# A bitonic sort of edge keys on VectorE: lanes sorted upwards, with steps over only the filled columns, and the lane's sign multiplied in ahead of stage eleven

## The chip, the cores and the metric

One core of one Trainium2 chip runs the whole program. The metric is the device time of one execution in microseconds; three runs are taken and their median is given. One further execution is recorded by the hardware profiler; all rows below are from it.

The engines are called as the profile calls them: PE is TensorE, DVE is VectorE, ACT is ScalarE, POOL is GpSimd, SP is SyncE. An engine works through its own instructions in order and waits for the others by semaphores.

## The reference, cut to what matters

The reference is four layers of a graph network over 12,500 nodes with 64 features and 200,000 edges. The edges come sorted by destination. Each layer normalises the features and gathers and sums over edges:

```python
edge_index = jnp.stack([src, dst])
h = jnp.maximum(_layernorm(x, axis=-1), 0.0)
x = x + _L0_gnn_ref(edge_index, edge_type_9, h, L0_gnn_weights, L0_gnn_biases)
h = jnp.maximum(_layernorm(x, axis=-1), 0.0)
x = x + _L1_gnn_ref(h, src, dst, L1_gnn_W, L1_gnn_b, L1_gnn_gamma, L1_gnn_beta)
h = jnp.maximum(_layernorm(x, axis=-1), 0.0)
x = x + _L2_gnn_ref(h, edge_index)
h = jnp.maximum(_layernorm(x, axis=-1), 0.0)
x = x + _L3_gnn_ref(h, edge_index, edge_attr_32, L3_gnn_We, L3_gnn_be, L3_gnn_W1, L3_gnn_b1, L3_gnn_W2, L3_gnn_b2)
return x
...
def _L2_gnn_ref(x, edge_index):
    dst, src = (edge_index[0], edge_index[1])
    msgs = x[src]
    return jax.ops.segment_sum(msgs, dst, num_segments=x.shape[0])
```

The first layer (`_L0_gnn_ref`) sums over the edges of a node in both directions and needs, for each node and each of nine edge types, the number of edges that arrive and the number that leave. The third sums at `edge_index[0]`, the source node, over messages of the destination node. Both want the edges in the order of their source as well, and that order is not given. The kernel makes it with a sort of its own: one f32 key for each edge, which holds the source's number, the edge's type and the destination.

## The kernel before, in words

The 200,000 edges are padded to `EPAD` = 200,704 = 128 x 1568 and lie as 128 partitions (the lanes) of `TILES` = 1568 columns. The sort works on lanes of `LANE` = 2048 columns, so that each lane has 1568 keys and 480 fillers of `PAD_KEY` = 3e38. Two buffers `key_buf[0]` and `key_buf[1]`, both in the tile `Z`, take turns: every step reads the one and writes the other, and `at[0]` says which one is current.

The program before the layers runs in this order, with DVE as the engine that nearly everything passes through.

- Preparation (lines 287 to 324): DVE forms the gates of the given order, the keys `key_f` (in `HY`), and `lane_sign`, a table of +1 and -1 for each lane and each round. Lines 317 to 319 write the keys into `key_buf[0]`, interleaved in two halves (columns 0 to 1023 of the lane to even places, the rest and the fillers to odd places), each times the sign of the lane: every second lane is negated, and so a lane that is sorted upwards afterwards is a lane sorted downwards in its keys.
- Blocks of the given order (lines 671 to 668): DVE counts edge types in blocks of 32 edges, SP writes the blocks to memory (line 542), and POOL gathers, from then on and beside the sort, 98 rows of blocks (line 570). ACT (line 845) and DVE (line 718) use them after the sort.
- `sort_keys`. First ten rounds inside each lane: round `b` is `mirrored(1 << b)` and then `distance(2 << d)` for `d` from `b - 1` down to 0. Each of these steps is a minimum and a maximum (lines 426 and 427, or 404 and 405) over half of the columns each; a step waits by `seen()` for the step before. The ten rounds sort the even and the odd places of a lane apart. Stage eleven (lines 469 and 470, with ten more `distance` steps) merges the two. Then come seven rounds between lanes: `flip` multiplies by a column of `lane_sign` (line 434), `quadrants` exchanges groups of 32 or 64 partitions through DMAs of SP and ACT (line 513) and takes a minimum (line 452), `turn` transposes blocks of 32 x 32 (line 441), and `within_lane` merges in each lane again. Lines 501 and 502 write the last step into `HY`.
- Blocks of the sorted keys (lines 686 to 668): DVE counts once more, SP writes the blocks (line 547), and POOL gathers 98 rows of them (line 581). DVE and ACT work on what is gathered, on the first normalisation and on the weights.
- The four layers follow, each in blocks of instructions that all engines enter together, with loops over tiles. POOL gathers rows of features for all edges (lines 1307, 1607 and 1707, 1568 gathers each).

The list `swaps` says which buffer is current and which group size is exchanged at each of the three calls of `quadrants`; SP and ACT are programmed from it. In the exchanges `halves(t, w)` splits the columns into blocks of `2w` and gives their lower and upper halves.

Of the kernel before, what the change touches and what calls it, by code (L numbers as in the profile page):

```python
# [26 lines left out]
ALU = mybir.AluOpType  # L27
# [3 lines left out]
P = 128  # L31
# [4 lines left out]
TILES = 1568  # L36
# [7 lines left out]
LANE = 1 << 11  # L44
# [60 lines left out]
def build(nc, x3, srcL, dstL, dstprev, typeL, attrT, w0, w1, b1r, gam, bet,  # L105
          weT, g1T, g1b, g2T, g2b, out):
    ctx = ExitStack()
    with ctx:
# [88 lines left out]
        with ExitStack() as st:  # L197
# [15 lines left out]
            with nc.Block() as block:  # L213
# [51 lines left out]
                def _(dve):  # L265
# [41 lines left out]
                    for k in range(7):  # L307
# [5 lines left out]
                    step(dve.tensor_tensor(lane_sign[:, 8:14], lane_sign[:, 0:6], lane_sign[:, 1:7], ALU.mult))  # L313
                    first = key_buf[0].rearrange("p (j t) -> p j t", t=2)
                    sign = lane_sign[:, 0:1]
                    half = LANE // 2
                    step(dve.tensor_scalar(first[:, :, 0], key_f[:, 0:half], sign, None, ALU.mult))
                    step(dve.tensor_scalar(first[:, 0:TILES - half, 1], key_f[:, half:TILES], sign, None, ALU.mult))
                    step(dve.tensor_scalar(first[:, TILES - half:half, 1],
                                           zero_c[:, 0:1].broadcast_to([P, LANE - TILES]), PAD_KEY, sign,  # L320
                                           ALU.add, ALU.mult))
                    split(src_i, ia, ib)
# [58 lines left out]
            sign = {n: lane_sign[:, n:n + 1] for n in range(14)}  # L381
            swaps, final = ((0, 5), (1, 6), (0, 5)), 1
            halves_of_nodes = (slice(0, NT // 2), slice(NT // 2, NT))

            def sort_keys(dve):
# [27 lines left out]
                def pairs():  # L413
# [3 lines left out]
                             (key_buf[a][:, 0::2], key_buf[a][:, 1::2]))  # L417

                def mirrored(k):

                    a = at[0]
                    src, dst = (key_buf[q].rearrange("p (m u j t) -> p m u j t", u=2, j=k, t=2)
                                for q in (a, 1 - a))
                    lo, hi = src[:, :, 0], src[:, :, 1]
                    seen()
                    step(dve.tensor_tensor(dst[:, :, 0], lo, hi[:, :, ::-1, :], ALU.min))
                    step(dve.tensor_tensor(dst[:, :, 1], lo[:, :, ::-1, :], hi, ALU.max))
                    at[0] ^= 1
# [31 lines left out]


                for b in range(10):
                    mirrored(1 << b)
                    for d in range(b - 1, -1, -1):
                        distance(2 << d)
                a = at[0]
# [1504 lines left out]
```

## Time and profile before

| | us |
|---|---|
| runs | 7688.39, 7696.96, 7697.41 |
| median | 7696.96 |
| the profiled execution | 7693.33 |
| its span | 7691.6 |

The span is the part of the execution in which the profile shows instructions; 1.7 us of the profiled execution lie around it. Its busy line and 40 slices show the engines over the whole span; tables of stretches cut it where one part of the program ends, which is how the rows further down are to be read. Times in them count from the start of the span. A name such as `Z<-Z 128x1024` is what an instruction writes and reads, with partitions times elements. A bracket behind an instruction is the idle time of its engine before it and what ended that.

### The profile page before, as it was taken

What the parts mean: (1) busy time and instruction counts of PE and PEld (TensorE: products, weight loads), DVE (VectorE), ACT (ScalarE), POOL (GpSimd) and SP (SyncE); (2) the same over time, 40 slices, a digit from 0 to 9 for tenths busy, and PEclk for the clock granted to TensorE, in tenths of its full rate; (3) what the DMA queues carried; (4) which work ended last, traced back from release to release, by engine and by line L of the source; (5) the groups of instructions that cost most, each with busy time, mean ns of one, the idle gap of its engine ahead of it and who ended that gap; (6) DMA issues with size and microseconds to landing.
All of it is one profiled execution on the core that took longest, in us unless ns stands there. A gap on an engine that the chain in (4) does not pass through costs nothing. (4 is left out here: it accounts for less than half of the span.)

```text
span 7691.6 us, 63710 instructions
## 1 busy us (share of the span) xinstructions
PE 1254.8 (16%) x5607; PEld 1008.7 (13%) x5607; DVE 3269.7 (43%) x9536; ACT 796.2 (10%) x2386; POOL 5267.0 (68%) x5618
## 2 busy tenths in 40 slices
PE   0000830000000000510000000000033333333336
PEld 0000410000000000410000000000033333333333
DVE  9986864444444444652222222222233333333332
ACT  0001841111111111210000000000000000000001
POOL 5106657777777777627777777776577777777776
PEclk6555965555555555755555555555555555555555
DMA  1002013333333333212222222221122222222221
GB/s 47 6 21 60 0 65 127 128 128 129 126 129 127 129 127 129 79 35 52 52 52 53 52 52 52 52 53 48 41 65 65 65 66 65 65 65 66 65 65 44
DMA packets 366334, 547.51 MB, mean 71 GB/s; under 512 B 116158, under 2 KB 216638, under 8 KB 364673
## 3 DMA queue, kind: packets, MB, share of 16 engines
q1 hardware_dynamic: 198018, 361.11, 12.5%
q0 software_dynamic: 168000, 184.57, 12.3%
q10 hardware_dynamic: 288, 1.57, 0.1%
q14 instruction: 23, 0.18, 0.0%
q8 instruction: 5, 0.08, 0.0%
HBM read 217.13 MB, written 326.54 MB: 71 GB/s over the span
## 5 line engine op out<-in xcount | busy, mean ns | idle before, releaser
L1607 POOL DMA_INDIRECT G<-htab,win x1568 | 1494.5, 953 | 601.7 <-issue 476.0
L1307 POOL DMA_INDIRECT G<-htab,win x1568 | 1530.8, 976 | 523.3 <-issue 342.6
L1707 POOL DMA_INDIRECT G<-htab,win x1568 | 1493.3, 952 | 478.4 <-issue 416.3
L1721 PE MATMUL bank<-We,attr 33*128 33x64 f32 x3136 | 764.3, 422 | 1381.2 <-DMA attr<-attrT 1379.8
L1721 PEld LDWEIGHTS bank<-We,attr 33*128 33x128 f32 x3136 | 696.9, 324 | 1448.7 <-issue 820.8
L1241 PE MATMUL bank<-ident,Wo 128*128 128x128 f32 (+1 forms) x4 | 1.5, 414 | 4110.0 <-PEq L1298 2059.2
L1748 DVE TENSOR_TENSOR D<-G,bank 128x256 f32<-128x256 f32 x392 | 165.2, 421 | 1190.9 <-DMA G<-htab,win 1186.3
L1617 DVE COPY win<-row_src 128x4 int32 (+1 forms) x396 | 68.0, 172 | 1275.9 <-DMA G<-htab,win 1275.9
L1340 DVE SCALAR_TENSOR_TENSOR Wo<-Wo,gate_dst,G 128x128 f32<-128x128 f32 x1568 | 545.5, 348 | 19.2
L1344 DVE SCALAR_TENSOR_TENSOR Wo<-Wo,gate_max,G 128x128 f32<-128x128 f32 x1568 | 540.3, 345 | 0.1
L1241 PEld LDWEIGHTS bank<-ident,Wo 128*128 128x128 f32 (+1 forms) x4 | 0.6, 167 | 4110.6 <-issue 4110.6
L1628 DVE SCALAR_TENSOR_TENSOR Wo<-Wo,gate_src,G 128x64 f32<-128x64 f32 x1568 | 450.4, 287 | 182.2
L1328 DVE COPY win<-row_dst 128x4 int32 (+1 forms) x396 | 67.7, 172 | 1067.9 <-ACT G L1318 1067.9
L1760 DVE SCALAR_TENSOR_TENSOR Wo<-Wo,gate_dst,D 128x64 f32<-128x64 f32 x1568 | 448.9, 286 | 158.3 <-DVE Wo L1760 9.8
L581 POOL DMA_INDIRECT HY<-src_blocks,src_blk_i x98 | 116.5, 1189 | 386.6 <-DMA src_blocks<-HY 357.1
L970 POOL DMA_INDIRECT R<-r,win x294 | 295.3, 1004 | 120.0 <-issue 80.1
L1731 ACT ACTIVATE D<-D 128x256 f32<-128x256 f32 x392 | 163.3, 417 | 1824.9 <-DVE D L1748 1824.9
L1316 ACT ACTIVATE G<-G 128x256 f32<-128x256 f32 x392 | 163.1, 416 | 1743.0 <-DMA G<-htab,win 1743.0
L1254 ACT ACTIVATE lasts<-bank 64x128 f32<-64x128 f32 (+1 forms) x3 | 0.9, 308 | 2012.3 <-PE bank L1243 2012.3
L1139 ACT ACTIVATE prod<-bank,C 128x64 f32<-128x64 f32 x882 | 193.2, 320 | 51.0 <-PE bank L1119 50.7
L404 DVE TENSOR_TENSOR Z<-Z 128x1024 f32<-128x1024 f32 x156 | 191.1, 1225 | 5.3
L1119 PE MATMUL bank<-w,hT 128*128 128x384 bf16 x882 | 192.3, 327 | 0.0
(304 smaller groups left out, 2599.5 us busy)
## 6 DMA issues: line engine op xcount, KB each, us to landing
r<-Wo SPq DMA_DIRECT2D x392, 512.0 KB, 2.8
r<-Wo SPq DMA_DIRECT2D x784, 128.0 KB, 1.8
G<-htab,win POOLq DMA_INDIRECT x4704, 2.5
attr<-attrT SPq DMA_DIRECT2D x392, 64.0 KB, 1.9
htab<-HY SPq DMA_DIRECT2D x6, 1568.0 KB, 5.2
R<-r,win POOLq DMA_INDIRECT x294, 2.4
X<-x SPq DMA_DIRECT2D x1, 3136.0 KB, 10.8
out<-X SPq DMA_DIRECT2D x1, 3136.0 KB, 8.9
```

Of the source, the lines that this page charges most:

```text
L404: step(dve.tensor_tensor(outs[0], ins[0], ins[1], ALU.min))
L970: pool.indirect_dma_start(R[:, q, k, :], None, table, bass.IndirectOffsetOnAxis(win[:, q, k:k + 1], 0)).then_inc(fetched[q], 16)
L1119: mm = pe.matmul(bank[3 * k + c][:, 0:384], left, right[:, cols], start=q == 0, stop=q == 3)
L1139: act.activation(prod[:, b, k, r, :], bank[3 * k + c][:, o:o + F], ACT.Copy, scale=C[:, bass.ds(m, 1), r:r + 1].rearrange("p a r -> p (a r ...
L1307: pool.indirect_dma_start(G[:, g, k, F:2 * F], None, htab[0], bass.IndirectOffsetOnAxis(win[:, g, k:k + 1], 0)).then_inc(gathered[g], 16)
L1340: dve.scalar_tensor_tensor(Wo[:, b, k, 0:2 * F], before[:, 0:2 * F], by_dst["gate"][:, t], G[:, g, k, F:3 * F], ALU.mult, ALU.add).then_in ...
L1344: dve.scalar_tensor_tensor(Wo[:, b, k, 2 * F:4 * F], before[:, 2 * F:4 * F], gate_max[:, t], G[:, g, k, 0:2 * F], ALU.add, ALU.max).then_i ...
L1607: pool.indirect_dma_start(G[:, g, k, :], None, htab[1], bass.IndirectOffsetOnAxis(win[:, g, k:k + 1], 0)).then_inc(gathered[g], 16)
L1628: dve.scalar_tensor_tensor(Wo[:, b, k, :], before, by_src["gate"][:, bass.ds(n * GRP + k, 1)], G[:, g, k, :], ALU.mult, ALU.add).then_inc( ...
L1707: pool.indirect_dma_start(G[:, g, k, :], None, htab[2], bass.IndirectOffsetOnAxis(win[:, g, k:k + 1], 0)).then_inc(gathered[g], 16)
L1721: mm = pe.matmul(bank[b][:, k * F:k * F + F], attr[:, b, k * P:k * P + P], We[:, :], start=True, stop=True)
L1760: dve.scalar_tensor_tensor(Wo[:, b, k, :], before, by_dst["gate"][:, bass.ds(n * GRP + k, 1)], D[:, b, k, :], ALU.mult, ALU.add).then_inc( ...
```

## The change

Preparation: the keys are copied to columns 0 to 1567 of `key_buf[0]` as they lie and without a sign, and columns 1568 to 2047 of both buffers are set to the filler. The ten rounds sort every lane upwards. Fillers are larger than all keys, and an exchange upwards leaves them where they are, so `filled(t, w)` cuts the steps of the ten rounds to the blocks of `w` columns that hold keys: `mirrored(k)` with blocks of `4k`, the new `filled_distance(w)` with blocks of `2w`. After the ten rounds `flip(0)` multiplies all 2048 columns by the lane's sign, and stage eleven and all that follows are as before, with the two buffers in exchanged roles (`swaps`). The two cut steps have blocks of 4, 8, 16 and so on up to 2048 columns; those of 512 columns and more fill all 2048.

```diff
--- before.py
+++ after.py
@@ -311,14 +311,9 @@
                     step(dve.tensor_scalar(lane_sign[:, 0:7], bits_i[:, :], -2.0, 1.0, ALU.mult, ALU.add))
                     seen()
                     step(dve.tensor_tensor(lane_sign[:, 8:14], lane_sign[:, 0:6], lane_sign[:, 1:7], ALU.mult))
-                    first = key_buf[0].rearrange("p (j t) -> p j t", t=2)
-                    sign = lane_sign[:, 0:1]
-                    half = LANE // 2
-                    step(dve.tensor_scalar(first[:, :, 0], key_f[:, 0:half], sign, None, ALU.mult))
-                    step(dve.tensor_scalar(first[:, 0:TILES - half, 1], key_f[:, half:TILES], sign, None, ALU.mult))
-                    step(dve.tensor_scalar(first[:, TILES - half:half, 1],
-                                           zero_c[:, 0:1].broadcast_to([P, LANE - TILES]), PAD_KEY, sign,
-                                           ALU.add, ALU.mult))
+                    step(dve.tensor_copy(key_buf[0][:, 0:TILES], key_f))
+                    for t in key_buf:
+                        step(dve.memset(t[:, TILES:LANE], PAD_KEY))
                     split(src_i, ia, ib)
                     step(dve.scalar_tensor_tensor(by_dst["row"][:, 0:TILES], ia, float(NT), ib, ALU.mult, ALU.add))
                     step(dve.tensor_copy(ident_b[:, :], ident[:, :]))
@@ -379,7 +374,7 @@
             last_id = tmp("last_id", [P, 1], I32)
             heads_copied = (24, 53)
             sign = {n: lane_sign[:, n:n + 1] for n in range(14)}
-            swaps, final = ((0, 5), (1, 6), (0, 5)), 1
+            swaps, final = ((1, 5), (0, 6), (1, 5)), 0
             halves_of_nodes = (slice(0, NT // 2), slice(NT // 2, NT))
 
             def sort_keys(dve):
@@ -416,10 +411,14 @@
                     exchange((key_buf[1 - a][:, 0::2], key_buf[1 - a][:, 1::2]),
                              (key_buf[a][:, 0::2], key_buf[a][:, 1::2]))
 
+                def filled(t, w):
+
+                    return t[:, 0:-(-TILES // w) * w]
+
                 def mirrored(k):
 
                     a = at[0]
-                    src, dst = (key_buf[q].rearrange("p (m u j t) -> p m u j t", u=2, j=k, t=2)
+                    src, dst = (filled(key_buf[q], 4 * k).rearrange("p (m u j t) -> p m u j t", u=2, j=k, t=2)
                                 for q in (a, 1 - a))
                     lo, hi = src[:, :, 0], src[:, :, 1]
                     seen()
@@ -459,10 +458,16 @@
                         distance(2 << b)
 
 
+                def filled_distance(w):
+
+                    a = at[0]
+                    exchange(halves(filled(key_buf[1 - a], 2 * w), w), halves(filled(key_buf[a], 2 * w), w))
+
                 for b in range(10):
                     mirrored(1 << b)
                     for d in range(b - 1, -1, -1):
-                        distance(2 << d)
+                        filled_distance(2 << d)
+                flip(0)
                 a = at[0]
                 src, dst = key_buf[a], key_buf[1 - a]
                 seen()
```

The first place is DVE's preparation, ahead of the sort; `Z` holds the key buffers, and `HY` the keys and the edges' numbers.

```order
 L311 TENSOR_SCALAR lane_sign<-bits_i 128x7
 L313 TENSOR_TENSOR lane_sign<-lane_sign 128x6
-L317 TENSOR_SCALAR Z<-HY,lane_sign 128x1024
-L318 TENSOR_SCALAR Z<-HY,lane_sign 128x544
-L319 TENSOR_SCALAR Z<-zero_c,lane_sign 128x480
+L314 COPY Z<-HY 128x1568
+L316 MEMSET Z 128x480 x2
 L279 TENSOR_SCALAR HY<-HY 128x1568
 L280 TENSOR_SCALAR HY<-HY 128x1568
```

Three instructions with the sign have given place to a copy and two memsets.

The second place is the fifth of the ten rounds on DVE, first as it was (the shape is partitions, blocks, and columns of half a block):

```order
L426 TENSOR_TENSOR Z<-Z 128x32x32
L427 TENSOR_TENSOR Z<-Z 128x32x32
L404 TENSOR_TENSOR Z<-Z 128x64x16
L405 TENSOR_TENSOR Z<-Z 128x64x16
L404 TENSOR_TENSOR Z<-Z 128x128x8
L405 TENSOR_TENSOR Z<-Z 128x128x8
L404 TENSOR_TENSOR Z<-Z 128x256x4
L405 TENSOR_TENSOR Z<-Z 128x256x4
L404 TENSOR_TENSOR Z<-Z 128x512x2
L405 TENSOR_TENSOR Z<-Z 128x512x2
```

and as it is after the change, where lines 425 and 426 are the mirrored step and 399 and 400 the exchange:

```order
L425 TENSOR_TENSOR Z<-Z 128x25x32
L426 TENSOR_TENSOR Z<-Z 128x25x32
L399 TENSOR_TENSOR Z<-Z 128x49x16
L400 TENSOR_TENSOR Z<-Z 128x49x16
L399 TENSOR_TENSOR Z<-Z 128x98x8
L400 TENSOR_TENSOR Z<-Z 128x98x8
L399 TENSOR_TENSOR Z<-Z 128x196x4
L400 TENSOR_TENSOR Z<-Z 128x196x4
L399 TENSOR_TENSOR Z<-Z 128x392x2
L400 TENSOR_TENSOR Z<-Z 128x392x2
```

The number and the order of the steps are the same; each has fewer blocks.

The third place is the end of the ten rounds on DVE, after the change:

```order
L399 TENSOR_TENSOR Z<-Z 128x392x2
L400 TENSOR_TENSOR Z<-Z 128x392x2
L433 TENSOR_SCALAR Z<-Z,lane_sign 128x2048
L474 TENSOR_TENSOR Z<-Z 128x1024
L475 TENSOR_TENSOR Z<-Z 128x1024
L399 TENSOR_TENSOR Z<-Z 128x1024
L400 TENSOR_TENSOR Z<-Z 128x1024
```

The multiplication by the sign (line 433) stands between the last step of the ten rounds and stage eleven (lines 474 and 475), where nothing stood before.

## Rows read from the trace of the kernel before

**Rows 1.** the page's busy line: us, share of the span, xinstructions

```profile
PE 1254.8 (16%) x5607; PEld 1008.7 (13%) x5607; DVE 3269.7 (43%) x9536; ACT 796.2 (10%) x2386; POOL 5267.0 (68%) x5618
```

**Rows 2.** stretches: length, busy us (x) of each engine, PEclk, DMA, GB/s

```profile
63.11:194.87 131.76, 0.00 (x0) 0.00 (x0) 129.88 (x111) 0.00 (x0) 101.69 (x79) 0.50 0.17 49
194.87:535.13 340.26, 0.00 (x0) 0.00 (x0) 315.32 (x251) 2.31 (x3) 26.27 (x20) 0.50 0.05 13
535.13:584.00 48.87, 6.36 (x70) 5.87 (x70) 40.35 (x41) 0.00 (x0) 0.00 (x0) 0.53 0.15 54
584.00:761.56 177.56, 7.90 (x16) 3.57 (x16) 118.08 (x142) 18.98 (x27) 116.53 (x99) 0.53 0.21 56
761.56:7691.00 6929.44, 1234.56 (x5466) 993.87 (x5466) 2614.02 (x8928) 774.90 (x2356) 5018.23 (x5398) 0.53 0.26 75
```

**Rows 3.** DVE's groups, 0 to 460: xcount | busy, mean ns | idle

```profile
L404 DVE TENSOR_TENSOR Z<-Z 128x1024 f32<-128x1024 f32 x136 | 166.6, 1225 | 4.6
L405 DVE TENSOR_TENSOR Z<-Z 128x1024 f32<-128x1024 f32 x135 | 164.6, 1219 | 0.0
...
L426 DVE TENSOR_TENSOR Z<-Z 128x1024 f32<-128x1024 f32 x10 | 12.2, 1224 | 0.3
...
L434 DVE TENSOR_SCALAR Z<-Z,lane_sign 128x2048 f32<-128x2048 f32 x7 | 9.0, 1286 | 0.2
...
L290 DVE CAST Z<-HY 128x1568 f32<-128x1568 int32 x1 | 1.0, 969 | 0.0
...
L644 DVE TENSOR_TENSOR blk_run<-blk_run,blk_cnt 128x512 f32<-128x512 f32 x1 | 0.7, 691 | 0.0
...
L672 DVE MEMSET not_first<- 128x512 bf16 x1 | 0.5, 485 | 0.1
```

**Rows 4.** all of line 404: ns min/median/max, first and last start

```profile
L404 DVE TENSOR_TENSOR Z<-Z x156: 1224/1225/1227, 67.9 to 532.7; 128x1024 f32<-128x1024 f32 x156
```

**Rows 5.** DVE in order of time: start, us, line, operation

```profile
25.99 0.75 DVE L317 TENSOR_SCALAR Z<-HY,lane_sign 128x1024 f32<-128x1024 f32 x1
...
27.44 0.97 DVE L279 TENSOR_SCALAR HY<-HY 128x1568 int32<-128x1568 int32 x1
...
65.50 1.23 DVE L426 TENSOR_TENSOR Z<-Z 128x1024 f32<-128x1024 f32 x1
...
67.89 1.23 DVE L404 TENSOR_TENSOR Z<-Z 128x1024 f32<-128x1024 f32 x1
```

**Rows 6.** the same of DVE and POOL around a multiplication by the sign

```profile
220.02 2.61 POOL L570 DMA_INDIRECT DT<-dst_blocks,dst_blk_i  x1 [0.30 <-issue]
221.22 1.29 DVE L434 TENSOR_SCALAR Z<-Z,lane_sign 128x2048 f32<-128x2048 f32 x1
222.54 2.31 DVE L441 STREAM_TRANSPOSE Z<-Z 128x2048 f32<-128x2048 f32 x1
222.94 0.94 POOL L570 DMA_INDIRECT DT<-dst_blocks,dst_blk_i  x1 [0.30 <-issue]
```

**Rows 7.** what starts behind the sort, with idle time and what ended it

```profile
485.90 1.28 ACT L845 ACT_TABLE_LOAD   x1 [485.90 <-issue]
...
535.13 1.98 DVE L501 TENSOR_TENSOR HY<-Z 128x1024 f32<-128x1024 f32 x1
...
584.00 0.94 POOL L581 DMA_INDIRECT HY<-src_blocks,src_blk_i  x1 [357.07 <-DMA src_blocks<-HY]
...
596.12 0.62 DVE L718 TENSOR_TENSOR prod<-X,node_n 128x448 f32<-128x448 f32 x1
...
761.56 0.24 POOL L1085 CAST hp<-HY 128x64 bf16<-128x64 f32 x1 [31.46 <-SPq L1075]
```

**Rows 8.** all gathers of line 570: ns min/median/max, first and last start

```profile
L570 POOL DMA_INDIRECT X<-dst_blocks,dst_blk_i x56: 940/956/1983, 69.4 to 157.7; - x56
L570 POOL DMA_INDIRECT DT<-dst_blocks,dst_blk_i x42: 940/955/2607, 160.0 to 225.4; - x42
```

## The prediction

> **What bounds the kernel now.** I read the busy line of the page first. The reader sees POOL at 68% and DVE at 43% of the span [rows 1], which says nothing yet about the sort, since the shares are means over stages with different limits. The table of stretches comes next. It is cut where the trace shows one part ending: the preparation and the first block search end at 63.11, the ten rounds of the sort inside a lane run to 194.87, the rest of the sort to 535.13, then come the block sums, the gather of blocks from 584.00 to 761.56, and the layers [rows 2]. In the ten rounds DVE is busy 129.88 of 131.76 us and no other engine does anything that DVE waits for: POOL's 101.69 us there are gathers whose rows are wanted much later. In the rest of the sort DVE is busy 315.32 of 340.26 us. So the ten rounds are bound by DVE alone, and a microsecond of DVE taken out of them moves the end of the sort by a microsecond.
>
> Whether that reaches the end of the kernel is read from what waits behind the sort. POOL's first gather of the source blocks starts at 584.00 after 357.07 us of idleness, and what ended it was the write of the blocks, which is made from the sorted keys [rows 7]. In the layers POOL has been waiting for the block switch (31.46 us) when its first conversion starts at 761.56 [rows 7]. Both are pushed by the sort; nothing there has a time of its own. I expect all that comes behind to shift as a whole.
>
> **The cut in the ten rounds.** A step of the network is a minimum and a maximum, each over half of the columns worked on. Today each takes all 2048 columns, so 1024 elements per instruction: 1225 and 1219 ns at line 404 and 405, 1224 ns at line 426 [rows 3]. The ten rounds hold 10 mirrored and 45 plain steps, 55 in all, 110 instructions. A step with blocks of 4·2^d columns occurs 10−d times (once mirrored, 9−d times plain). After the change it stops at the end of the block in which the 1568 keys end:
>
> d = 0 to 3 (blocks of 4, 8, 16, 32): 1568 columns, 480 fewer, in 10+9+8+7 = 34 steps: 16,320 columns. d = 4: 1600 columns, 448 fewer, 6 steps: 2,688. d = 5: 1664, 384 fewer, 5 steps: 1,920. d = 6: 1792, 256 fewer, 4 steps: 1,024. d = 7 to 9: nothing in 3+2+1 = 6 steps. Together 21,952 columns, where minimum and maximum of a step share its columns.
>
> What a column costs: the same operation on f32 takes 691 ns for 512 elements and 1225 ns for 1024 [rows 3], so (1225−691)/512 = 1.043 ns each, and the new sizes (784 to 896 elements) lie between these two. An instruction of 784 should read 691 + 272 × 1.043 = 975 ns. The fixed part of an instruction and the wait between steps stay: now a pair starts every 67.89 − 65.50 = 2.39 us [rows 5], which would become 2.39 − 480 × 1.043 ns = 1.89 us. The gain is 21,952 × 1.043 ns = 22.9 us, none of it beside other work.
>
> Is the price per column the same for short runs? The runs are 2 to 1024 columns long at line 404, and its 156 instructions lie between 1224 and 1227 ns [rows 4]. The new ones keep strides and run lengths; only the number of runs falls. So I take 1.043 for all.
>
> **The added sign.** One instruction of 128x2048 by the lane's sign now stands behind the ten rounds and ahead of stage eleven, in the chain of buffers, so each neighbour waits for it. The same instruction stands seven times in the stretch to 460: 1286 ns [rows 3], and from the start of one to the start of the next instruction 222.54 − 221.22 = 1.32 us [rows 6]. That is +1.3 us. Behind it on DVE is stage eleven; nothing else waits. It is also one more swap of the two key buffers, so the exchanges between quadrants go the other way round, with as many transfers of the same size: nothing.
>
> **The preparation.** Today three instructions write the keys with their sign: from 25.99 to the start of the next at 27.44, 1.45 us [rows 5]. In their place stand a copy of 1568 f32 columns and two memsets of 480. A cast of the same 1568 columns takes 969 ns and a memset of 512 columns 485 ns [rows 3]: 0.97 + 2 × 0.485 = 1.94 us at most, +0.5 us. The memsets could be as cheap as nothing (a total of −0.5) or as dear per column as an exchange (2 × 480 × 1.043 ns = 1.0, about the same total); I take +0.5, and the ends are −0.5 and +0.6.
>
> **The gathers beside it.** POOL's 98 gathers of the destination blocks (56 and 42) run from 69.4 on beside the sort. The longest of the 56, which meet only exchanges, takes 1983 ns [rows 8]; the one at 220.02, in which a multiplication by the sign runs, 2.61 us [rows 6]. The added multiplication falls into this stretch, at about 63.6 + 131.76 − 22.9 = 172, and may lengthen one of them by about 0.6 us (2.61 − 1.98). It costs nothing: the last begins at 225.4 [rows 8], and their rows are wanted first by ScalarE at 485.90 and by DVE at 596.12 [rows 7], 260 us later, less 21 by the change. If the cover were gone, one microsecond of POOL there would be one of the kernel.
>
> The sum: −22.9 + 1.3 + 0.5 = −21.1 us against the profiled execution, 7693.33 us (its span is 7691.6): 7672.2. The median of the runs shown is 7696.96, 3.6 above the profiled one; the mean of the three runs and the profiled one is 7694.0. From it the sum gives 7672.9. I say 7673.
>
> A page of the Trainium skill bears on the gathers: by SBUF — State Buffer, section Who interferes with whom, a VectorE instruction with two SBUF inputs contends with a GpSimd one that reads SBUF, and whichever issues first makes the other wait in full. By that rule DVE could be the one that waits; here the 1224 to 1227 ns of line 404 [rows 4] were measured with and without gathers beside them, so in this trace it is POOL that waits, and the sum by the rule's other half is the second rival's.
>
> **Rivals.** *The gain is partly given back later.* The layers take 6929 us, 90% of the span, and POOL is busy 5018 us of them [rows 2]. A start that is 21 us earlier could let their loops of gathers and sums fall into another phase; the three runs of one and the same kernel already differ by 9.0 us (7688.39 to 7697.41). If so much were lost, 7673 + 9 = 7682 or a little above. For it: the layers are long. Against it: nothing in them is timed from outside, and their starts shift together. Chance 0.11.
>
> *DVE waits for POOL.* With other lengths of the exchanges, a gather could begin just ahead of one and hold it up. The price is at most one gather, 0.94 us at 222.94 [rows 6], for each of the 98: 92 us, 7673 + 92 = 7765. It turns slower from 21.1/98 = 0.22 us per gather on. Against it: no exchange in the trace is lengthened by even 3 ns [rows 4]. Chance 0.02.
>
> *The cut shapes run at a lower rate.* Line 501 is also a minimum over 1024 f32 and takes 1.98 us [rows 7], 0.75 us more than line 404, because its pattern is another. If the 98 cut instructions (49 steps) lost that share at 784 to 896 columns, 0.75 × 784/1024 = 0.58 us each, they would cost 57 us: 7673 + 57 = 7730. It decides from the same 0.22 us per instruction. Against it: line 501 reads and writes through a pattern of four levels, the cut ones keep the strides that line 404 has now. Chance 0.02.
>
> *The change does not do what it says.* If the steps kept 1024 elements, only the added 1.8 us would be seen: 7695. The order of DVE's instructions after the change has 392x2, 49x16, 7x128 and so on in these places, so this gets no more than 0.01.
>
> **The numbers.** The forecast has 0.84, with its own range 7666 to 7680 (the scatter of the runs, 4.5 us to either side, and the ends of the preparation). Changes under 0.2%, 15.4 us of 7696.96, can't be told from none in this kernel; so faster means below 7681.6. The forecast lies in it but for a corner; of the first rival about a fifth does too. Faster 0.85, same 0.11, slower 0.04. The range 7664 to 7683 takes in the forecast's and most of the first rival.
>
> **What would show it.** In the profile of the changed kernel: exchanges of the first rounds with 784 elements at about 975 ns (800 at 991, 832 at 1025, 896 at 1092), pairs every 1.89 us; the ten rounds over 108.9 us instead of 131.8; a multiplication by the sign of 1.29 us right behind them; stage eleven starting at about 174; POOL's first source gather at about 563 instead of 584 and its first conversion at about 740 instead of 762; then the layers as long as before, 6929 us. The prediction is wrong in its first term if the exchanges are not about 250 ns shorter, and in its reach if the layers begin 21 us earlier and end less than 15 us earlier.

## The result, and the profile after

The median after is 7676.33 us over 17 runs (7670.59 to 7683.07), that of the kernel before 7689.38 us over 17 runs (7684.44 to 7697.41). The ratio is 0.9981, 95% interval 0.9973 to 0.9988. In the means it is 7675.9 against 7690.8, 14.9 us less. The forecast was 21.1 us less and 7673; the time lies in the range 7664 to 7683, and the kernel is faster, but by 0.19%, just inside the 0.2% that had been called no change. About a third of the gain is missing. (Of the three runs of before on which the prediction was made, median 7696.96, two are among the highest of the 17.) The profiled execution after has 7676.47 us and a span of 7674.6.

The stretches of the kernel after, cut where [rows 2] cut those of before; columns are the length, the busy time of PE, PEld, DVE, ACT and POOL with the number of instructions, the granted PE clock, the DMA share and GB/s:

```profile
63.40:172.24 108.84, 0.00 (x0) 0.00 (x0) 106.96 (x112) 0.00 (x0) 85.74 (x56) 1.00 0.16 48
172.24:513.64 341.40, 0.00 (x0) 0.00 (x0) 316.44 (x252) 2.31 (x3) 55.30 (x43) 1.00 0.07 16
513.64:562.48 48.84, 7.18 (x70) 6.63 (x70) 40.34 (x41) 0.00 (x0) 0.00 (x0) 1.00 0.15 54
562.48:741.16 178.68, 9.20 (x16) 4.16 (x16) 118.10 (x142) 18.97 (x27) 116.42 (x98) 0.97 0.20 55
741.16:7674.60 6933.44, 1232.12 (x5466) 991.29 (x5466) 2617.46 (x8928) 775.74 (x2356) 5022.90 (x5398) 0.53 0.26 75
```

The ten rounds take 108.84 us where they took 131.76. The rest of the sort, now with the multiplication by the sign at its start, takes 341.40 instead of 340.26. The last two lines are the ones to compare with care. From the first source gather to the layers it takes 178.68 us instead of 177.56; in all traces below this lies between 177 and 179, for either kernel. The layers take 6933.44 us. The line of before in [rows 2] stops at 7691.00 and has 6929.44; to the end of its span, 7691.6, it is 6930.0. (The clock column is PE's granted clock; its 1.00 and 0.50 in the sort change between executions of either kernel: a second trace of the kernel after has 0.50 in the same rounds, a second one of before 1.00. PE does nothing there.)

The groups of DVE up to 300 us in the kernel after: elements, count, then busy us, mean ns and idle us.

```profile
L399 DVE TENSOR_TENSOR Z<-Z 128x1024 f32<-128x1024 f32 x48 | 58.8, 1225 | 1.6
...
L399 DVE TENSOR_TENSOR Z<-Z 128x784 f32<-128x784 f32 x30 | 29.2, 975 | 1.0
L400 DVE TENSOR_TENSOR Z<-Z 128x784 f32<-128x784 f32 x30 | 29.0, 968 | 0.0
...
L399 DVE TENSOR_TENSOR Z<-Z 128x800 f32<-128x800 f32 x5 | 5.0, 991 | 0.2
...
L399 DVE TENSOR_TENSOR Z<-Z 128x832 f32<-128x832 f32 x4 | 4.1, 1025 | 0.1
...
L425 DVE TENSOR_TENSOR Z<-Z 128x784 f32<-128x784 f32 x4 | 3.9, 974 | 0.1
...
L399 DVE TENSOR_TENSOR Z<-Z 128x896 f32<-128x896 f32 x3 | 3.3, 1092 | 0.1
```

They are to be held against [rows 3] and against the sizes that were predicted: 975 ns for 784 elements, 991 for 800, 1025 for 832 and 1092 for 896, with 1225 for those left at 1024.

The preparation in the kernel after, DVE in order of time: start, us, engine, line, operation.

```profile
25.92 0.97 DVE L314 COPY Z<-HY 128x1568 f32<-128x1568 f32 x1
26.94 0.97 DVE L316 MEMSET Z<- 128x480 f32 x2
27.82 0.91 DVE L279 TENSOR_SCALAR HY<-HY 128x1568 int32<-128x1568 int32 x1
```

The new three instructions take from 25.92 to 27.82. The same view of DVE and POOL at the end of the ten rounds:

```profile
171.43 2.21 POOL L575 DMA_INDIRECT X<-dst_blocks,dst_blk_i  x1 [0.31 <-issue]
172.24 1.28 DVE L433 TENSOR_SCALAR Z<-Z,lane_sign 128x2048 f32<-128x2048 f32 x1
173.56 1.23 DVE L474 TENSOR_TENSOR Z<-Z 128x1024 f32<-128x1024 f32 x1
173.94 1.65 POOL L575 DMA_INDIRECT DT<-dst_blocks,dst_blk_i  x1 [0.30 <-issue]
```

The multiplication runs from 172.24 to the start of stage eleven at 173.56. What starts behind the sort is to be held against [rows 7]; first POOL's first source gather in order of time (start, us, in brackets the idle time and what ended it):

```profile
562.48 0.94 POOL L586 DMA_INDIRECT HY<-src_blocks,src_blk_i  x1 [322.14 <-DMA src_blocks<-HY]
```

and then its first conversion in the layers, in the same view:

```profile
741.22 0.24 POOL L1090 CAST hp<-HY 128x64 bf16<-128x64 f32 x1 [32.76 <-SPq L1080]
```

Both are earlier, by 21.52 us (584.00) and by 20.34 us (761.56), and are released by the same things as before. So the gain arrives at the layers, and what is missing is lost within them. The page's groups of the sums in the last loop (line 1760 before, 1765 after) show a first sign of it; the last columns are busy us, mean ns, idle us before, and what ended that idle time. Of the kernel before:

```profile
L1760 DVE SCALAR_TENSOR_TENSOR Wo<-Wo,gate_dst,D 128x64 f32<-128x64 f32 x1568 | 448.9, 286 | 158.3 <-DVE Wo L1760 9.8
```

and of the kernel after:

```profile
L1765 DVE SCALAR_TENSOR_TENSOR Wo<-Wo,gate_dst,D 128x64 f32<-128x64 f32 x1568 | 448.3, 286 | 168.3 <-DVE Wo L1765 30.8
```

The idle time of this group has grown by 10 us. The part that is put down to the group's own preceding sum has grown from 9.8 to 30.8, but that part holds only the longer pauses: in the kernel before, three sums of four have some 0.13 us ahead of them that is put down to nothing, and one sum in 16 now has 0.24, which is counted whole. So 10 us is what DVE lost here, and the 30.8 serves below only as a mark by which the kernels are told apart.

### The profile page after: what moved, and what is told of

It is laid out like the page before. It is cut to its first block and busy times, and to the rows that moved or that the text cites. A ratio compares the mean times of both kernels' runs of the same rounds, so it can differ in the third digit from the quotient of the medians.

```text
span 7674.6 us, 63711 instructions
## 1 busy us (share of the span) xinstructions
PE 1254.5 (16%) x5607; PEld 1007.5 (13%) x5607; DVE 3251.6 (42%) x9537; ACT 797.0 (10%) x2386; POOL 5284.6 (69%) x5618
## 5 line engine op out<-in xcount | busy, mean ns | idle before, releaser
L1765 DVE SCALAR_TENSOR_TENSOR Wo<-Wo,gate_dst,D 128x64 f32<-128x64 f32 x1568 | 448.3, 286 | 168.3 <-DVE Wo L1765 30.8
L399 DVE TENSOR_TENSOR Z<-Z 128x1024 f32<-128x1024 f32 (+3 forms) x156 | 181.2, 1162 | 5.3
```

The source lines that it names most:

```text
L399: step(dve.tensor_tensor(outs[0], ins[0], ins[1], ALU.min))
L1765: dve.scalar_tensor_tensor(Wo[:, b, k, :], before, by_dst["gate"][:, bass.ds(n * GRP + k, 1)], D[:, b, k, :], ALU.mult, ALU.add).then_inc( ...
```

## The experiments

Four theories were held against each other. *Theory 1*: what comes behind the sort shifts as a whole, and the missing 6 us are scatter from run to run. *Theory 2*: the changed program's layers are slower whatever the time at which they start, because the program has another layout; in its form *2a* what counts is the number of DVE instructions ahead of the loops, in *2b* any change of the program's length. *Theory 3*: the layers take longer when they start earlier. The kernel after has one DVE instruction more than the kernel before: three instructions of the preparation made way for a copy and two memsets, and the multiplication by the sign was added.

What each profile is read for: the start of POOL's first source gather and of its first conversion; the lengths of the first and of the last loop over edges, from the start of their first gather to the start of their last (1568 gathers each; lines 1307 and 1707 before, a few lines on in the others); and, in the last loop, that part of DVE's idle time ahead of a sum which is put down to the sum before it. (The loop between the two, line 1607, takes 1971.0 us in before and in after.) The tables of all experiments are put together here, so that each can be read against the others. "DVE" is the number of DVE instructions more than in the kernel before. Kernels between two lines of dashes form a group: they ran on one chip, beside runs of the kernel before; times of different groups are compared only by their ratios.

```text
kernel          DVE   gather  layers   first    last   idle   ratio to before (95%)      mean, us
                      from    from     loop     loop   in it                             from before
before            0   584.0   761.6   2007.1  1969.9    9.8
after            +1   562.5   741.2   2010.2  1971.8   30.8   0.9981 (0.9973 to 0.9988)  -14.9
-----
before_again      0   583.9   762.1   2005.8  1969.3   10.9   1.0000 (0.9991 to 1.0009)    0.0
after_again      +1   562.8   739.9   2009.2  1971.3   32.4   0.9979 (0.9969 to 0.9988)  -15.9
full_width       +1   585.6   763.4   2010.2  1970.3   30.5   1.0009 (1.0000 to 1.0018)   +8.0
plus16          +17   583.9   762.6   2005.8  1970.6    9.4   1.0001 (0.9992 to 1.0010)   +1.5
-----
one_memset        0   562.6   741.1   1998.4  1968.3    4.1   0.9964 (0.9952 to 0.9976)  -26.6
before_plus1     +1   583.8   761.5   2003.2  1970.4   28.4   1.0008 (0.9999 to 1.0017)   +6.2
after_pad16     +17   564.5   742.2   1999.6  1972.2    4.0   0.9970 (0.9957 to 0.9983)  -21.4
pool_plus1        0   583.8   761.7   2000.3  1972.5    3.7   1.0002 (0.9993 to 1.0011)   +1.9
-----
after_third      +1   562.8   740.7   2003.8  1969.5   31.0   0.9982 (0.9973 to 0.9991)  -13.1
one_memset_2      0   562.8   739.8   1997.7  1968.7    4.7   0.9975 (0.9966 to 0.9984)  -20.5
no_copy           0   561.8   739.7   1997.1  1969.0    4.4   0.9974 (0.9964 to 0.9984)  -20.7
after_plus1      +2   562.8   741.2   1997.8  1968.4    4.2   0.9975 (0.9965 to 0.9984)  -19.6
```

**The cut taken back** (full_width).

```diff
-                    return t[:, 0:-(-TILES // w) * w]
+                    return t[:, 0:LANE]
```

> The changed kernel with the cut of the ten rounds taken back (every step over 2048 columns again), and the new preparation and the multiplication by the sign kept. Theory 1 (the cut is the whole gain, 21,952 columns at 1.043 ns on DVE's path, and what comes behind shifts as a whole): exchanges of 1024 elements at 1224 ns, ten rounds 131.8 us instead of 108.8, first source gather of POOL at about 585.4, time about 1.7 us above the kernel before. Theory 2 (the changed program's layers are some 6 us slower whatever their start, by another layout of its instructions): about 7.7 us above the kernel before. Theory 3 (the layers take longer when they start earlier): about 1.7 us above.

Measured: ratio 1.0009 (1.0000 to 1.0018), 8.0 us above before in the mean. The ten rounds end at 195.22, when the multiplication starts:

```profile
192.82 1.23 DVE L399 TENSOR_TENSOR Z<-Z 128x1024 f32<-128x1024 f32 x1
193.96 1.22 DVE L400 TENSOR_TENSOR Z<-Z 128x1024 f32<-128x1024 f32 x1
195.22 1.29 DVE L433 TENSOR_SCALAR Z<-Z,lane_sign 128x2048 f32<-128x2048 f32 x1
196.54 1.23 DVE L474 TENSOR_TENSOR Z<-Z 128x1024 f32<-128x1024 f32 x1
```

So the exchanges are at 1.23 us again and the first source gather starts at 585.6, 1.6 us later than before, as theory 1 says of that part. But the time is 8.0 above before and not 1.7, and the first loop, which here starts at 1077.9 where that of before starts at 1075.6, takes 2010.2 us. The early start of theory 3 is not there, and the slow loop is. This speaks for theory 2, and it shows that the cut itself is not what slows the layers.

**A pure delay** (plus16).

```diff
-                flip(0)
+                for _ in range(17):
+                    flip(0)
```

> The changed kernel with 16 more multiplications by the sign behind the one it has (each pair cancels), a pure delay of DVE of 16 x 1.32 = 21.1 us at the end of the ten rounds; nothing else differs. It puts the layers where the kernel before has them, at about 762. Theory 1: 21.1 us above the changed kernel and within 1 us of the kernel before. Theory 2 (slower layers by the layout of the program): 21.1 us above the changed kernel and some 6 us above the kernel before. Theory 3 (the layers take longer when they start earlier): only about 15 us above the changed kernel, and level with the kernel before.

Measured: ratio 1.0001 (0.9992 to 1.0010), and 7691.2 us in the mean where the kernel after has 7673.8 in the same group: 17.4 us for a delay of 16 x 1.32 = 21.1. Its layers start at 762.6, so the delay was served in full; 3.7 us came back in the layers, the first loop at 2005.8. That is what theory 3 says; theory 2 holds only if the 16 instructions have undone what the one had done.

**The same kernels again** (after_again, before_again).

> The changed kernel once more, unaltered. Theory 1: about 21 us below the kernel before, and the 15 us between the means of the first 17 runs were scatter of the layers. Theories 2 and 3: about 15 us below again. In the trace the stretch up to POOL's first source gather should again end 21.5 us earlier than that of the kernel before by all theories; the layers' length tells the scatter from one execution to the next.

> The kernel before once more, unaltered, for a second trace of it and as a measure of the scatter: ratio 1.000 by all theories. POOL's first source gather at 584.0 within 0.5 us and the layers from 761.6; the layers' own length, 6930 us in the first trace, may differ by several us if the scatter of the runs (13 us from the fastest to the slowest) arises there.

Measured: 0.9979 (0.9969 to 0.9988), 15.9 us under before in the mean, and 1.0000 for before against itself. The scatter from run to run is 3 to 5 us (standard deviation) in all kernels up to here, too little for theory 1: two groups of 17 and 10 runs of the kernel after agree on 15 to 16 us. Much of the scatter arises between the first and the second loop, where the traces have 302 to 311 us for one and the same code.

With six traces the intervals of DVE in the first loop can be laid side by side. A turn of it is unrolled to four groups; a group is a copy and eight sums. Between 1500 and 2100 us, the medians of the eight intervals from start to start are 0.21 or 0.23, 0.27 and then 0.26 us in every group of before, before_again and plus16. In after, after_again and full_width one group of the four has 0.31 us as its fifth interval. DVE and POOL of the kernel after in order of time, at that place (start, us, line, operation):

```profile
2008.03 0.34 DVE L1349 SCALAR_TENSOR_TENSOR Wo<-Wo,gate_max,G 128x128 f32<-128x128 f32 x1
2008.34 0.35 DVE L1345 SCALAR_TENSOR_TENSOR Wo<-Wo,gate_dst,G 128x128 f32<-128x128 f32 x1
2008.61 0.34 DVE L1349 SCALAR_TENSOR_TENSOR Wo<-Wo,gate_max,G 128x128 f32<-128x128 f32 x1
2008.72 1.06 POOL L1312 DMA_INDIRECT G<-htab,win  x1 [0.30 <-issue]
2008.87 0.34 DVE L1345 SCALAR_TENSOR_TENSOR Wo<-Wo,gate_dst,G 128x128 f32<-128x128 f32 x1
2009.13 0.34 DVE L1349 SCALAR_TENSOR_TENSOR Wo<-Wo,gate_max,G 128x128 f32<-128x128 f32 x1
```

and of the kernel before, at the same sums of the same group of a turn:

```profile
2005.90 0.34 DVE L1344 SCALAR_TENSOR_TENSOR Wo<-Wo,gate_max,G 128x128 f32<-128x128 f32 x1
2006.17 0.34 DVE L1340 SCALAR_TENSOR_TENSOR Wo<-Wo,gate_dst,G 128x128 f32<-128x128 f32 x1
2006.43 0.34 DVE L1344 SCALAR_TENSOR_TENSOR Wo<-Wo,gate_max,G 128x128 f32<-128x128 f32 x1
2006.60 1.01 POOL L1307 DMA_INDIRECT G<-htab,win  x1 [0.30 <-issue]
2006.69 0.34 DVE L1340 SCALAR_TENSOR_TENSOR Wo<-Wo,gate_dst,G 128x128 f32<-128x128 f32 x1
2006.95 0.34 DVE L1344 SCALAR_TENSOR_TENSOR Wo<-Wo,gate_max,G 128x128 f32<-128x128 f32 x1
```

Above, 2008.03 to 2008.34 is 0.31 us, once per turn of 20.5 us; below, each interval is 0.26 or 0.27. The late start is called the stall from here on. Of the 98 turns it stands in the 96 that the program runs as a loop; the first and the last, which `pipeline` writes out apart, have none. The gather beside these sums takes 1.06 us above and 1.01 below, and ends some 0.3 us behind the last sum in both. In the last loop a stall shows as a larger gap. Here is the copy and the four sums of one group in the kernel after, in order of time; a bracket is an idle time that the sum ahead ended:

```profile
6011.77 0.40 DVE L1745 COPY win<-row_dst 128x4 int32 x1
6011.84 0.33 DVE L1765 SCALAR_TENSOR_TENSOR Wo<-Wo,gate_dst,D 128x64 f32<-128x64 f32 x1
6012.33 0.70 DVE L1765 SCALAR_TENSOR_TENSOR Wo<-Wo,gate_dst,D 128x64 f32<-128x64 f32 x2 [0.16 <-DVE Wo L1765]
6013.27 0.28 DVE L1765 SCALAR_TENSOR_TENSOR Wo<-Wo,gate_dst,D 128x64 f32<-128x64 f32 x1 [0.24 <-DVE Wo L1765]
```

and a group of the kernel before, where x4 is four sums without a break:

```profile
6009.89 0.29 DVE L1740 COPY win<-row_dst 128x4 int32 x1
6009.96 1.53 DVE L1760 SCALAR_TENSOR_TENSOR Wo<-Wo,gate_dst,D 128x64 f32<-128x64 f32 x4
```

The gap of 0.24 us stands in 96 of the 98 turns of the kernel after, at the fourth sum of this one group of four, and nowhere in the kernel before. The gap of 0.16 is not part of the change: it stands in 44 turns after and in 50 before. From these gaps come the 30.8 and the 9.8 us of the page.

**One instruction more in the kernel before, and one less in the kernel after** (before_plus1, one_memset).

```diff
+                    step(dve.memset(length[:, :], 0.0))
```

> The kernel before with one more VectorE instruction at the end of the preparation, a memset of one column (about 0.06 us), and nothing else. Theory 2a: the loop of line 1307 takes 2010 us instead of 2006 and the last loop about 1971.5 instead of 1969.6, idle time ahead of the sums of the last loop 31 us instead of 10; about 5 to 6 us above the kernel before. Theories 1 and 3: level with the kernel before within 1 us, loops as before.

```diff
-                    for t in key_buf:
-                        step(dve.memset(t[:, TILES:LANE], PAD_KEY))
+                    step(dve.memset(Z[:, 0:2 * LANE].rearrange("p (k l) -> p k l", l=LANE)[:, :, TILES:LANE], PAD_KEY))
```

> The changed kernel with its two memsets of the fillers made one instruction over both buffers (2 x 480 columns): the same work, and one VectorE instruction fewer ahead of everything, so that all later VectorE instructions stand as many places from the start as in the kernel before. Theory 2a (a fixed place in the unrolled body of the loops at lines 1345 and 1765 stalls VectorE once per turn when the program is one instruction longer: 0.05 us in the first loop, 0.24 us in the last, 98 turns each): the stalls are gone, the loop of line 1312 takes 2006 us instead of 2010, that of line 1712 about 1970 instead of 1971.5, idle time ahead of the sums of the last loop about 10 us instead of 31; in all about 5 to 6 us under the changed kernel and 20 to 21 under the kernel before. Theory 1 (scatter) and theory 3 (start of the layers): as the changed kernel, 15 to 16 us under the kernel before, the loop of line 1312 at 2010.

Measured: before_plus1 has ratio 1.0008 (0.9999 to 1.0017), 6.2 us above before in the mean, with an interval that just reaches no change (above pool_plus1, of the same group, it is 4.2); one_memset 0.9964 (0.9952 to 0.9976). The latter's six runs scatter from 7651.91 to 7678.28, with a standard deviation of 10 us; a second group of runs of it stands below. So the times of these two alone would not carry the reading, and their traces have to. In this group all first loops are shorter by some 6 us, so they are held against each other: 2003.2 for before_plus1, 1998.4 to 2000.3 for the three others. The last loops of this group (1968.3 to 1972.5) don't follow the stall. The group of the sums in the last loop, with busy us, mean ns, idle us and its end, of before_plus1:

```profile
L1761 DVE SCALAR_TENSOR_TENSOR Wo<-Wo,gate_dst,D 128x64 f32<-128x64 f32 x1568 | 446.1, 284 | 168.1 <-DVE Wo L1761 28.4
```

and of pool_plus1, which has no DVE instruction more (its edit stands below):

```profile
L1761 DVE SCALAR_TENSOR_TENSOR Wo<-Wo,gate_dst,D 128x64 f32<-128x64 f32 x1568 | 445.6, 284 | 157.7 <-DVE Wo L1761 3.7
```

A memset of one column, in a kernel that has nothing else of the change, brings the mark of 28.4 us and the interval of 0.31 us at the same fifth place. That is theory 2a, without the sort.

**Controls** (after_pad16, pool_plus1): 16 DVE instructions more than in the kernel after, with a delay of 2 us in place of 21, and one instruction more on another engine.

```diff
+                    for _ in range(16):
+                        seen()
+                        step(dve.memset(length[:, :], 0.0))
```

> The changed kernel with 16 more VectorE instructions at the end of the preparation, memsets of one column one after the other (some 0.1 us each, 1 to 2 us in all), so that VectorE has as many instructions as in the kernel with 16 more multiplications, without their 21 us of delay. Theory 2a: the stalls are gone as they were there (first loop 2006 us), time 3 to 4 us under the changed kernel. Theory 3: first loop 2010 us since the layers start early, time 1 to 2 us above the changed kernel.

```diff
+                    step(pool.memset(eps_c[:, :], EPS))
-                    dve.wait_ge(cst, 13)
+                    dve.wait_ge(cst, 14)
```

> The kernel before with one more GpSimd instruction at the start, a memset of one column that is repeated (0.2 us, where GpSimd has nothing to do until 69 us), VectorE's instructions as before. Theory 2a (the place of VectorE's own instructions matters): loops 2006 and 1970 us and level with the kernel before. Theory 2b (any change of the program's length does it): the first loop 2010 us and 5 to 6 us above the kernel before.

Measured: after_pad16 0.9970 (0.9957 to 0.9983), its first source gather 1.7 to 2 us later than after's for the 16 memsets, and no interval of 0.31 us; its layers start at 742.2, as early as those of after, and its first loop is among the short ones. That rules theory 3 out. pool_plus1 is level with before, 1.0002 (0.9993 to 1.0011), without the stall: theory 2b falls, as far as one instruction on one other engine can test it.

**Side by side on one chip** (after_third, one_memset_2, no_copy, after_plus1). no_copy lets the instruction that forms the keys write them into the key buffer, and drops the copy:

```diff
-                    step(dve.scalar_tensor_tensor(high_i, high_i, 18, code_i, ALU.logical_shift_left,
+                    step(dve.scalar_tensor_tensor(key_buf[0][:, 0:TILES].bitcast(I32), high_i, 18, code_i, ALU.logical_shift_left,
...
-                    step(dve.tensor_copy(key_buf[0][:, 0:TILES], key_f))
```

> The changed kernel a third time, on the same chip as the three other kernels of this group, to compare them side by side. Theory 2a (the stalls of VectorE in the loops follow the number of VectorE instructions ahead of them): 15 to 16 us under the kernel before, with an interval of 0.31 us at the fifth of the eight sums in one group of four in the loop of line 1312. Theory 1 (scatter): 21 us under it.

> The changed kernel with one memset over both buffers instead of two, again. Theory 2a: 20 to 21 us under the kernel before and 5 us under the changed kernel of this group, no interval of 0.31 us. Theory 1: level with the changed kernel within 1 us.

> The changed kernel with the keys written straight into the first key buffer by the instruction that forms them (line 304), so that the copy of 1568 columns (0.97 us) goes; the two memsets stay, and VectorE again has as many instructions as in the kernel before. Theory 2a: no interval of 0.31 us, and 21 to 22 us under the kernel before, 6 us under the changed kernel. Theory 1: 1 us under the changed kernel.

> The changed kernel with one more VectorE instruction at the end of the preparation (a memset of one column), two more than in the kernel before. Theory 2a in its sharper form (the stall sits at a fixed place of VectorE's instruction stream, so that one instruction more ahead of the loop moves it one place earlier in the loop's body): the interval of 0.31 us stands at the fourth of the eight sums instead of the fifth, in the same group of four; the time within 2 us of the changed kernel. A rival (the stall goes with the odd number of instructions): no interval of 0.31 us, and 5 us under the changed kernel.

Measured, beside the same 31 runs of before: after_third 0.9982 (0.9973 to 0.9991), 13.1 us less in the mean; one_memset_2 0.9975 (0.9966 to 0.9984), 20.5 less; no_copy 0.9974 (0.9964 to 0.9984), 20.7 less; after_plus1 0.9975 (0.9965 to 0.9984), 19.6 less. Between after_third, 7668.0 us in the mean with a standard error of 0.9, and one_memset_2, 7660.6 with 1.3, lie 7.4 us for the same work in one instruction less. Two views tell them apart. The gathers of the first loop in after_third, ns min/median/max, first and last start:

```profile
L1312 POOL DMA_INDIRECT G<-htab,win x1568: 951/955/1252, 1055.4 to 3059.2; - x196
```

and the group of its sums in the last loop, with busy us, mean ns, idle us and its end:

```profile
L1765 DVE SCALAR_TENSOR_TENSOR Wo<-Wo,gate_dst,D 128x64 f32<-128x64 f32 x1568 | 446.8, 285 | 168.5 <-DVE Wo L1765 31.0
```

The same gathers in one_memset_2:

```profile
L1311 POOL DMA_INDIRECT G<-htab,win x1568: 951/955/1131, 1054.0 to 3051.7; - x196
```

and the same sums:

```profile
L1764 DVE SCALAR_TENSOR_TENSOR Wo<-Wo,gate_dst,D 128x64 f32<-128x64 f32 x1568 | 446.1, 284 | 157.8 <-DVE Wo L1764 4.7
```

From these the first loop takes 3059.2 - 1055.4 = 2003.8 us and 3051.7 - 1054.0 = 1997.7.

How a late sum of DVE gets into the time is read from POOL's gathers, for the first loop goes at their pace. Between two gathers POOL is idle for 0.305 us each time, 477.6 us per loop in all fourteen traces; so the loop grows only where gathers grow. The one that grows is the one shown above beside the sums, the eighth of the 16 of a turn: its median is 1007 ns in each of the nine traces without the stall and 1061 to 1065 in each of the five with it. Summed over the loop that gather takes 4.9 us more in after than in before, and 5.7 us of the 6.1 between after_third and one_memset_2. That the sums hold it up is read from its end, 0.3 us behind the last sum in the median of every trace; no run tried the loop without the sums.

Two guesses fell here. The sharper form of 2a had the stall move one place up with one more instruction; after_plus1 has none at all (first loop 1997.8, idle 4.2 us). Its rival, the odd number of instructions, fits after_plus1 but not plus16 and after_pad16, which have 17 more, an odd number, and no stall. So the stall stands with one instruction more and not with 0, 2 or 17. This counts instructions as the profile does, without the waits for semaphores. The multiplication by the sign brings a wait of its own, the memset of before_plus1 none. With waits counted too, before_plus1 has one more than before and stalls, and one_memset and no_copy have one more and don't, so that count doesn't sort the kernels. What in the machine makes the stall is open.

no_copy and one_memset_2 are level and beat both kernels. The first source gather of no_copy is 1.0 us earlier for want of the copy (561.8 against 562.8), which is too little for the runs to show.

## Why the prediction was right or wrong, point by point

*The bound of the ten rounds.* Right: DVE is busy 106.96 of 108.84 us there, and the sort's end moved by what DVE saved.

*The cut, -22.9 us.* Right to 0.1 us: 131.76 - 108.84 = 22.92. The price per column held for every size, short runs included, and full_width put it back.

*The added sign, +1.3.* Right: 172.24 to 173.56 is 1.32 us, and 16 more of them moved the layers by what they cost.

*The preparation, +0.5.* Right: 25.92 to 27.82 is 1.90 us, against 1.45 before [rows 5]: +0.45.

*The gathers beside it.* Their cost was nothing, as said, but their course was not foreseen: see the last section. The one in which the new multiplication runs took 2.21 us at 171.43, 0.6 more than the 1.59 of its neighbours; 0.6 had been forecast, on top of 1.98. The last of the 98 begins at 238.8 instead of 225.4 [rows 8] and is still some 225 us early. By the Trainium skill, SBUF — State Buffer, section Who interferes with whom, whoever issues first makes the other wait; in this trace the one that waits is POOL again, since DVE's exchanges stay at the lengths that their columns give.

*The reach: "I expect all that comes behind to shift as a whole".* This step failed. The stretches up to the layers did shift, by 21.5 and 20.3 us. The layers did not keep their length: the first loop over edges is 3.1 us longer in the first pair of traces, 3.4 in the second and 6.1 between after_third and one_memset_2; the last one 0.8 to 2 us in these three pairs. The first loop goes at the pace of POOL's gathers, one gather of each turn runs beside a chain of DVE's sums, and it became 0.05 us longer when one of these sums started late. I had counted what the change does to DVE's work and left out what it does to DVE's program: one instruction more ahead of loops that are unrolled and run 96 turns. The means of the runs give 13 to 16 us of gain where the sort saves 21. The prediction had named as its sign of failure that the layers begin 21 us earlier and end less than 15 us earlier. They begin 20.3 us earlier; the end is 14.9 us earlier in the means of the 17 runs and 17.0 in the two spans. So the sign lies at its edge, and what decides is the length of the loops.

*The time.* That 7676.33 comes so near to 7673 is in part luck. The sum started from 7694.0, the mean of four executions, where the 17 runs of the kernel before have a mean of 7690.8. From there it gives 7669.7, and the mean after, 7675.9, lies 6.2 us above that; a start 3.2 us too high hid half of the miss.

*The rivals.* The first, "the gain is partly given back later", is what happened, for another reason than the one given (another phase of the gathers and sums because of an earlier start; after_pad16 starts as early and has short loops). Against it stood "nothing in them is timed from outside", which did not bear on what came. The second and the third, DVE waiting for POOL and cut shapes at a lower rate, did not occur: no exchange is longer than its columns say. Nor the fourth.

*The chances.* Faster by over 0.2% had 0.85; the measured 0.19% is at the edge of it, so the class that had 0.11 came out. The first three terms give -21.15 and the runs -14.9, so the layers lost about 6 us; the three pairs of traces have 5.0, 5.4 and 6.9 for it in the first and the last loop together.

## What to carry to other kernels

Where one engine alone bounds a stage and its operations have a straight line of cost over columns, a cut of columns can be summed to a tenth of a microsecond from two rows of the trace; do that sum per size, with the count of each size. Before the whole of it is expected at the end, look at whether the change alters the number of instructions ahead of long unrolled loops, and compare the loops' lengths in the two traces first: 0.05 us in one place of a turn and 96 turns are 4.8 us of a gain of 21. An engine that is idle for half of a loop, as DVE is in the first one, can still lengthen the loop, where the engine that sets the pace is held up beside it. Where a change adds an instruction, a form with the same count as before is cheap to try; here one memset instead of two gave the lost third back.

## What the runs showed of the hardware that was not expected

POOL's gathers beside the sort became slower when DVE's exchanges became shorter. All gathers of line 575 (570 before) in the kernel after: ns min/median/max, first and last start.

```profile
L575 POOL DMA_INDIRECT X<-dst_blocks,dst_blk_i x56: 940/1591/2210, 69.7 to 171.4; - x56
L575 POOL DMA_INDIRECT DT<-dst_blocks,dst_blk_i x42: 940/956/1978, 173.9 to 238.8; - x42
```

The median of the first 56 went from 956 to 1591 ns [rows 8]. Beside exchanges of 784 elements each gather ends once per pair, 1.89 us from one to the next (167.64, 169.53, 171.43 in the trace); beside those of 1024 three gathers fit two pairs, 4.79 us. The gather seems to wait for a break between two exchanges, and the shorter pair leaves room for one; that reading was not tested by itself.

The second is the stall. In the kernels with just one DVE instruction more than before, made in three ways (a multiplication by the sign with the cut, the same without the cut, a memset of one column), one sum in 32 of the first loop starts 0.05 us late and one sum in 16 of the last loop 0.10 us late, in 96 turns each. In the last loop DVE's idle time ahead of the sums grows by 10 us with it, from some 158 to some 168, and the loop by 2 us at most. In the first loop it is a gather of POOL that carries the 0.05 us into the time; the other gathers of the turn add or take away a few us from trace to trace, which is why the loop grew by 3 to 6. What the stall is stays open, and so does why it comes with one instruction more and not with two or 17.
